# A four-layer cross-attention block on Trainium2: the last two experts tile by tile, and token tile 0 ahead of tile 1 into the second attention

### What is the reference?

```python
# layer 1, feed-forward: 8 experts of 512 hidden, all computed, gates of the top 2
h = gelu(einsum('th,ehi->tei', xt, W1) + b1)
o = einsum('tei,eih->teh', h, W2) + b2
y = einsum('te,teh->th', gates, o)
# layer 2, attention: 16 heads of 64, context of 256
lat, c = layernorm(latents), layernorm(context)
q = lat @ Wq;  k, v = split(c @ Wkv)
attn = softmax(clip(q @ k.T * 64**-0.5, -11, 11))
out = (attn @ v) @ Wo + bo
# layer 3, attention: one head of 128
q, k, v = texto @ Wq + bq, imagen @ Wk + bk, imagen @ Wv + bv
out = softmax(q @ k.T * scale) @ v
```

### What does the change do?

It makes each of the last two experts in one product group per token tile, tile 0 of both first, and adds each to `x` by itself. Statistics, normalising and turning of layer 2's input are done per token tile. The queries come in five tiles: one and one step of the attention, then two, two and two, each for one token tile only, and `Q2H`, `Q2L` are laid out by attention step. The first tile of values, made ahead of the experts before, and the other three are made around the start of the attention. The eight experts' share of the rounding of layer 2's feed-forward weights is put under six. Keys and values of layer 3 are made behind the attention, in float32 where they were float16 halves, and the filler matmuls there go from 13 to 8.

```diff
+QUERY_TILES = [(0, 1), (1, 1), (2, 2), (4, 2), (6, 2)]     # (first attention step, steps)
...
-    o += [("norm", "f1"), ("k_low", 0), ("k", 3), ("norm_end", "f1"), ("v", 0)] + turn("f1")
-    o += [..., ("k_low", 3), ("v_low", 0), ("w1_low", 2), ("w1_low", 3), ("piece_low", 5)]
+    o += [("norm", "f1"), ("k_low", 0), ("k", 3), ("norm_end", "f1")] + turn("f1")
+    o += [..., ("k_low", 3), ("w1_low", 2), ("w1_low", 3), ("piece_low", 5)]
...
-    early = (2, 2, 2, 2, 3, 3, 3, 0)
-    for e in range(E):
-        o += [("h", u) for u in (2 * e + 3, 2 * e + 4) if u < NU] + [("o", e)] + ... + weight_ops(early[e])
-        o += ... + weight_ops(early[e] and 2)
-
-    o += [("exp_table", 0), ("v", 1), ("v", 2), ("v", 3), ("k3", 0), ("v3", 0), ("add_o", E - 1)]
-
-    o += [("norm", "a2"), ("v_low", 1), ("norm_end", "a2"), ("v_low", 2)] + turn("a2") + [("v_low", 3)] + [("k3_low", 0), ("bq", 0)]
-    o += [("q", 0), ("q", 1), ("s", 0), ("e", 0), ("q", 2), ("s", 1)]
+    early, late = (2, 2, 3, 3, 3, 3, 0, 0), (2, 2, 2, 2, 3, 3, 0, 0)
+    ahead = [[u for u in (2 * e + 3, 2 * e + 4) if u < NU] for e in range(E)]
+    ahead[E - 3], ahead[E - 2] = ahead[E - 3] + ahead[E - 2], []
+    for e in range(E - 2):
+        o += [("h", u) for u in ahead[e]] + [("o", e)] + ... + weight_ops(early[e])
+        o += ... + weight_ops(late[e])
+    o += [("exp_table", 0), ("last_o", (E - 2, 0)), ("add_o", E - 3), ("last_o", (E - 1, 0)), ("add_last_o", (E - 2, 0)), ("last_o", (E - 2, 1)), ("add_last_o", (E - 1, 0))]
+    o += [("stats", ("a2", 0)), ("norm", ("a2", 0)), ("last_o", (E - 1, 1)), ("add_last_o", (E - 2, 1)), ("v", 0), ("norm_end", ("a2", 0)), ("turn", ("a2", 0)), ("v", 1)]
+    o += [("add_last_o", (E - 1, 1)), ("stats", ("a2", 1)), ("norm", ("a2", 1)), ("v_high", 0), ("v_low", 0), ("q", 0), ("norm_end", ("a2", 1))]
+    o += [("v_high", 1), ("v_low", 1), ("q", 1), ("s", 0), ("turn", ("a2", 1)), ("e", 0), ("v", 2), ("v_high", 2), ("q", 2), ("s", 1), ("v_low", 2)]
     for n in range(NI + 3):
-        o += [("s", n + 2)] * (n + 2 < NI) + [("e", n + 1)] * (n + 1 < NI) + [("p", n)] * (n < NI) + [("q", n + 3)] * (n + 3 < NC)
+        o += [("s", n + 2)] * (n + 2 < NI) + [("e", n + 1)] * (n + 1 < NI) + [("p", n)] * (n < NI) + [("v", 3), ("v_high", 3), ("v_low", 3)] * (n == 0) + [("q", n + 2)] * (n in (1, 2))
...
     o += [("quant_x", (j, i, i + 1)) for i in (1, 2) for j in range(TT)] + [("norm", ("f2", j)) for j in range(TT)]
+    o += [("k3", 0), ("v3", 0), ("bq", 0)]
...
     # GpSimd, TensorE and VectorE, by token tile
+                    if n[0] == "a2":
+                        j = slice(n[1], n[1] + 1)
+                        g.tensor_tensor(RSTD[:, j], VAR[:, j], MHALF[:, 0:1], ALU.pow).then_inc(EV["rstd_ready"], 1)
...
+                if step == "add_last_o":
+                    e, j = k
...
+                    V.scalar_tensor_tensor(col(X, j), b[:, 0:D], G[:, j, e:e + 1], col(X, j), ALU.mult, ALU.add).then_inc(EV["last_added"], 1)
...
+                if step == "last_o":
+                    e, j = k
...
+                    for m in range(M1):
+                        u, h = (e * M1 + m) // HU % NH, m % HU * T + j * P
+                        mm(b, HF[:, u, h:h + P], w2(e, m), start=m == 0, stop=False)
+                    fill(add_bias(b, "b2", rows=SEL[:, e * P:(e + 1) * P]), "last_o", k)
                 if step == "q":
...
-                    for i in range(2):
-                        c = AT["L2q"][0] + (2 * k + i) * P
-                        z = mm(b[:, i * T:(i + 1) * T], STAGE[:, c:c + P], QTF[:, :], start=True, stop=True)
+                    for i in range(2 * n):
+                        c = AT["L2q"][0] + (2 * (first % NC) + i) * P
+                        z = mm(col(b, i), STAGE[:, c:c + P], col(QTF, half), start=True, stop=True)
...
                 if step == "m3":
-                    fill(product(b[:, 0:T], wh("L3q"), wl("L3q"), K3H[:, :], K3L[:, :]), "m3", 0)
+                    c = AT["L3q"][0]
+                    fill(mm(b[:, 0:T], STAGE[:, c:c + D], K3F[:, :], start=True, stop=True), "m3", 0)
                 if step == "bias3":
-                    fill(product(until_free("bias3", 0)[:, 0:T], BQH[:, :], BQL[:, :], K3H[:, :], K3L[:, :]), "bias3", 0)
+                    fill(mm(until_free("bias3", 0)[:, 0:T], BQF[:, :], K3F[:, :], start=True, stop=True), "bias3", 0)
...
-FILLERS = {("turn", ("f2", 0)): [(13, None, 0)], ...
+FILLERS = {("turn", ("f2", 0)): [(8, None, 0)], ...
```

More of the change, by code:

```diff
@@ L153, in order_of_steps @@
     o += [("k", 0), ("k", 1)] + both("add_base0") + [("norm", "a1"), ("k", 2), ("norm_end", "a1")]
-    o += [("norm", "f1"), ("k_low", 0), ("k", 3), ("norm_end", "f1"), ("v", 0)] + turn("f1")
-    o += [("k_low", 1), ("k_low", 2), ("logits1", 0), ("route", "1"), ("f1_halves", 0), ("h", 0), ("h", 1), ("h", 2), ("k_low", 3), ("v_low", 0), ("w1_low", 2), ("w1_low", 3), ("piece_low", 5)]
+    o += [("norm", "f1"), ("k_low", 0), ("k", 3), ("norm_end", "f1")] + turn("f1")
+    o += [("k_low", 1), ("k_low", 2), ("logits1", 0), ("route", "1"), ("f1_halves", 0), ("h", 0), ("h", 1), ("h", 2), ("k_low", 3), ("w1_low", 2), ("w1_low", 3), ("piece_low", 5)]
@@ L158, in order_of_steps @@
     fill = [range(6 + 2 * e, min(8 + 2 * e, len(PIECES))) for e in range(E)]
-    early = (2, 2, 2, 2, 3, 3, 3, 0)
-    for e in range(E):
-        o += [("h", u) for u in (2 * e + 3, 2 * e + 4) if u < NU] + [("o", e)] + [("w1", e + 4)] * (e + 4 < E) + [("piece", i) for i in fill[e]] + weight_ops(early[e])
-        o += [("w1_low", e + 4)] * (e + 4 < E) + [("piece_low", i) for i in fill[e]] + ([("add_o", e - 1)] if e else []) + weight_ops(early[e] and 2)
-    o += [("exp_table", 0), ("v", 1), ("v", 2), ("v", 3), ("k3", 0), ("v3", 0), ("add_o", E - 1)]
@@ L166, in order_of_steps @@
-    o += [("norm", "a2"), ("v_low", 1), ("norm_end", "a2"), ("v_low", 2)] + turn("a2") + [("v_low", 3)] + [("k3_low", 0), ("bq", 0)]
-    o += [("q", 0), ("q", 1), ("s", 0), ("e", 0), ("q", 2), ("s", 1)]
+    early, late = (2, 2, 3, 3, 3, 3, 0, 0), (2, 2, 2, 2, 3, 3, 0, 0)
+    ahead = [[u for u in (2 * e + 3, 2 * e + 4) if u < NU] for e in range(E)]
+    ahead[E - 3], ahead[E - 2] = ahead[E - 3] + ahead[E - 2], []
+    for e in range(E - 2):
+        o += [("h", u) for u in ahead[e]] + [("o", e)] + [("w1", e + 4)] * (e + 4 < E) + [("piece", i) for i in fill[e]] + weight_ops(early[e])
+        o += [("w1_low", e + 4)] * (e + 4 < E) + [("piece_low", i) for i in fill[e]] + ([("add_o", e - 1)] if e else []) + weight_ops(late[e])
@@ L227, in tiles_of @@
         return [(("o", k), ("expert_added", k + 1))]
+    if step == "last_o":
+        e, j = k
+        return [(("last_o", k), ("last_added", TT * j + e - (E - 2) + 1))]
     if step == "q":
@@ L246, in tiles_of @@
     if step == "k3":
-        return [(("k3", 0), ("k3_low", 1))]
+        return [(("k3", 0), ("k3_ready", 1))]
     if step == "v3":
@@ L275 @@
 SCALED = [(_s, _k) for _s, _k in ORDER if _s in ("abs_x", "abs_h")]
-NORMED = [(_n, _j) for _s, _n in ORDER if _s == "norm_end" and _n not in ("c", "a1") for _j in range(TT)]
+NORMED = [_k for _s, _n in ORDER if _s == "norm_end" and _n not in ("c", "a1") for _k in ([(_n, 0), (_n, 1)] if isinstance(_n, str) else [_n])]
 NORMED += [_k for _s, _k in ORDER if _s == "center"]
@@ L296, in bank_in_attention @@
         return 2 * (k[0] % 2) + k[1]
-    return {"q": lambda: 4 + k % 2, "av": lambda: 4 if k < NI - 1 else 0, "turn_o": lambda: 5, "proj": lambda: 6 + k, "turn_w": lambda: 1 + k}.get(name, lambda: None)()
+    return {"v": lambda: (6, 7, 6, 6)[k], "q": lambda: (4, 5, 7, 7, 7)[k], "av": lambda: 4 if k < NI - 1 else 0, "turn_o": lambda: 5, "proj": lambda: 6 + k, "turn_w": lambda: 1 + k}.get(name, lambda: None)()
 def place_tiles():
@@ L321 @@
         FILL_NO[_tile] = _filled[_tile[0]]
-FILLERS = {("turn", ("f2", 0)): [(13, None, 0)], ("turn_h", 0): [(7, "u2_used", TT), (7, "fp4_scaled", TT + 1)], ("turn", ("a3", 0)): [(4, None, 0)],
+FILLERS = {("turn", ("f2", 0)): [(8, None, 0)], ("turn_h", 0): [(7, "u2_used", TT), (7, "fp4_scaled", TT + 1)], ("turn", ("a3", 0)): [(4, None, 0)],
             ("turn_p3", 0): [(4, None, 0)], ("turn", ("f3", 0)): [(5, None, 0)], ("logits3", 0): [(2, None, 0)], ("turn_f3", (0, 0)): [(2, None, 0)],
@@ L382, in flamingo_core @@
         KTH, KTL = sb("keysT_hi", [P, NJ, T], F16), sb("keysT_lo", [P, NJ, T], F16)
-        K3H, K3L = (sb(n, [P, T], F16) for n in ("keys3T_hi", "keys3T_lo"))
-        M3F, B3F, V3F = (sb(n, [P, T], F32) for n in ("query_keys3", "bias_keys3", "values3"))
-        BQH, BQL = sb("query_bias3_hi", [P, P], F16), sb("query_bias3_lo", [P, P], F16)
+        K3F, M3F, B3F, V3F = (sb(n, [P, T], F32) for n in ("keys3T", "query_keys3", "bias_keys3", "values3"))
+        BQF = sb("query_bias3", [P, P], F32)
         words = E * EXPERT_COLS
@@ L409, in flamingo_core @@
         AT3 = STAGE[:, AT["L2k"][0]:AT["L2k"][0] + TT * N3].rearrange("p (a b) -> p a b", a=TT)
```

(74 more changed lines are left out.)

### What did one profiled run look like?

How to read it: one execution, slowest core, us unless ns; L and a number is a source line. 1 busy time by engine, 2 the same in 40 slices (tenths; PEclk the granted TensorE clock), 3 DMA queues, 4 the chain that set the end, 5 groups by cost and what they waited for, 6 DMA issues and landing times.

```text
span 138.1 us, 2743 instructions; the slowest of 8 cores (136.9 to 138.1 us)
## 1 busy us (share of the span) xinstructions
PE 102.5 (74%) x977; PEld 76.2 (55%) x977; DVE 103.6 (75%) x334; ACT 75.2 (54%) x173; POOL 13.5 (10%) x39
## 2 busy tenths in 40 slices
PE   0154752689899999999786667949878568779883
PEld 0132431466769999996554656849625226345362
DVE  0766987779698769985747889797896996765961
ACT  3369465225699865463767968874415132324540
POOL 7531001021000000000100000000040001203000
PEclk9999999999999999999999999999999999999999
DMA  4899999996000000000000000000000000000001
GB/s 93 134 272 277 338 316 322 344 325 235 0 0 0 0 5 0 0 0 7 0 0 0 5 0 5 0 0 5 0 0 2 5 0 2 0 0 0 0 11 31
DMA packets 3281, 9.44 MB, mean 68 GB/s; under 512 B 500, under 2 KB 1268, under 8 KB 3268
## 3 DMA queue, kind: packets, MB, share of 16 engines
q1 hardware_dynamic: 3268, 9.26, 22.5%
HBM read 9.13 MB, written 0.13 MB: 67 GB/s over the span
## 4 chain that ended last, share of the span: by engine, by line
PE 42%; DVE 34%; ACT 14%; issue 6%; DMA 2%; POOL 1%; DVEq 0%; ACTq 0%
PE bank L1317 11%; PE bank L1168 5%; PE bank L1182 5%; PE bank L1169 4%; PE bank L1170 4%; DVE experts L1059 4%; ACT experts L665 3%; PE bank L1327 2%; ACT experts L672 2%; DMA x_in<-x_dram 2%; DVE stats L751 2%; DVE weights_lo L894 2%; PE bank L1454 2%; DVE experts L1065 1%; PE bank L1343 1%
## 5 line engine op out<-in xcount | busy, mean ns | idle before, releaser
L1317 PE MATMUL bank<-experts,hidden 128*128 128x128 f32 x128 | 16.4, 279 | 0.0
L645 ACT ACTIVATE hidden<-bank,vectors 128x256 f32<-128x256 f32 x32 | 12.4, 483 | 6.3 <-PE bank L1170 6.2
L1317 PEld LDWEIGHTS bank<-experts,hidden 128*128 128x128 f32 x128 | 15.6, 192 | 0.2
L1192 PE MATMUL bank<-zeros 128*128 128x512 f16 x49 | 12.2, 379 | 1.8 <-DVE fp_hidden L1098 1.6
L1182 PE MATMUL bank<-identity,normed 128*128 128x128 f32 x14 | 4.1, 352 | 12.0 <-DVE normed L884 9.7
L1059 DVE TENSOR_TENSOR experts<-experts 128x1024 f16<-128x1024 f32 (+1 forms) x9 | 9.9, 1104 | 0.9 <-ACT experts L672 0.9
L1182 PEld LDWEIGHTS bank<-identity,normed 128*128 128x128 f32 x14 | 2.1, 151 | 14.7 <-issue 6.0
L1356 PE MATMUL bank<-values_one_hi,experts 128*128 128x65 f16 x64 | 6.6, 194 | 4.2 <-DVE experts L1065 4.2
L539 POOL TENSOR_TENSOR tail_rstd<-tail_var_eps,minus_half 128x2 f32<-128x2 f32 x6 | 4.1, 696 | 55.7 <-DVE tail_var_eps L850 55.7
L665 ACT ACTIVATE experts<-bank 128x512 f32<-128x512 f32 x16 | 8.7, 601 | 1.0 <-PE bank L1343 1.0
L541 POOL TENSOR_TENSOR rstd<-var_eps,minus_half 128x2 f32<-128x2 f32 x5 | 3.7, 746 | 52.0 <-DVE var_eps L859 32.3
(11 more groups left out here) (286 smaller groups left out, 309.9 us busy)
## 6 DMA issues: line engine op xcount, KB each, us to landing
experts<-experts_dram SPq DMA_DIRECT2D x8, 512.0 KB, 12.8
weights_stage<-weights_dram SPq DMA_DIRECT2D x3, 512.0 KB, 8.2
weights_stage<-weights_dram SPq DMA_DIRECT2D x1, 832.0 KB, 19.4
weights_stage<-weights_dram SPq DMA_DIRECT2D x1, 640.0 KB, 18.8
fp_weight_rows<-fp_rows_dram SPq DMA_DIRECT2D x1, 576.0 KB, 17.3
weights_stage<-weights_dram SPq DMA_DIRECT2D x1, 424.0 KB, 6.0
weights_stage<-weights_dram SPq DMA_DIRECT2D x1, 196.0 KB, 18.1
bias_rows<-bias_rows_dram SPq DMA_DIRECT2D x1, 131.2 KB
```

The costliest lines, as they stand in the source:

```text
L645: z = a.activation(HF[:, k % NH, i * T:(i + 1) * T], b[:, i * T:(i + 1) * T], ACT.Gelu, bias=VEC[:, m:m + 1], scale=1.0)
L1192: mm(b[:, :], ZERO[:, 0:P], ZERO[:, :], start=True, stop=True)
L1317: mm(col(b, j), HF[:, u, h:h + P], w2(k, m), start=m == 0, stop=False)
```

### How long did it take before?

| | |
|---|---|
| time, median of 3 runs | 139.88 us (139.77 to 140.61) |
| profiled execution | time 139.99 us, span 138.1 us (cores 136.9 to 138.1) |
| granted TensorE clock, the eight cores | 0.997 to 1.0 |
| busy share of the span | TensorE 74%, VectorE 75%, ScalarE 54%, GpSimd 10% |
| chain that ended last | TensorE 42%, VectorE 34%, ScalarE 14%, issue 6%, DMA 2% |

### Did it help?

About level: a run takes 0.42% less time than it did.

The changed kernel took 139.25 us (median of 20 runs, 138.85 to 139.60) against 139.75 us before (20 runs, 139.32 to 140.61): a ratio of 0.9958, 95% interval 0.9949 to 0.9968. It is 0.5 us faster, where 137.4 us was forecast.

The account below looks back on a forecast made before the run. Between experts and second-layer attention a serial chain, not one engine, was taken to hold the kernel. 139.9 - 4.0 (3.4 first scores, 0.6 value eviction) + 1.5 given back = 137.4 us, range 135.8 to 139.4.

Parts of the forecast that it names:

- the giving back: Inside the second-layer attention: moved value evictions and a fifth query tile were charged 1.5 us against the 4.0 us gained.
- A serial chain bounds the entry, and starting it from token tile 0 shortens it: Between experts and second-layer attention: engines take turns for 6.8 us; starting from tile 0 brings first scores 3.4 us earlier.
- The first value tile ahead of the experts costs 0.6 us: Ahead of the expert phase: the values' first eviction stood on the path; moving it away gains another 0.6 us.
- Some 3.7 us of VectorE work meets 2.2 us of idle time, so 1.5 us is given back: Inside the second-layer attention: moved VectorE work of 3.7 us exceeds the ramp's 2.2 us idle, costing 1.5 us.
- The third attention's keys and values cost nothing behind the attention: Behind the second-layer attention: this work goes where TensorE ran filler products, so nothing was charged.
- The strongest way to the other side: Experts and attention: no moved eviction fits idle time and VectorE delays tile 0 by 1 us; 0.7 us loss, 140.6 us.

### Why was the prediction wrong?

**The forecast.** It said 137.4 us: 4.0 us off the entry into the second attention, 1.5 us given back inside it. Measured were 139.25 us, 0.5 us below the kernel before. The step that failed is the giving back: 4.1 us went back and not 1.5, of which 1.4 us is a term that the forecast did not have.

**The main cause** of the missing time is that term, TensorE's clock. The change brought TensorE to the scores of the fifth attention step before their queries were ready. It idled 1.94 us, and behind that stretch the granted clock fell from 1.00 to 0.50 on six of eight cores, in a place where TensorE was on the path: eight float32 matmuls took 1.64 us, not 1.16 us. With nothing but seven filler matmuls put into the idle stretch the clock stayed at 1.00 on every core and the kernel took 137.89 us (0.9861 of before, 0.9843 to 0.9880), so the clock cost 1.4 us, where 1.9 us were missing. The changed kernel's own cores say the same: at the end of the attention's last step the two whose clock did not fall there were 1.36 us ahead of the mean of the six others. The Trainium skill, "TensorE: Matmul & The Clock Gate", Part 1, says that the throttled state is the default and that activity releases it, with 1.2 and 2.4 GHz as the two states; by that rule, the trace agrees: the level fell behind the idle stretch on six of eight cores, and on none once the stretch was filled.

**Step by step.**

- "A serial chain bounds the entry, and starting it from token tile 0 shortens it": right. In the mean of the cores it took 6.87 us from the last expert product to the first scores before and 3.22 us after; 3.4 us of saving were forecast and 3.65 us came. That the two are so close is partly luck, since the parts missed both ways. Tile 0's sum was put 1.0 us ahead of the last product's end, and its second product ended 2.0 us ahead; from the last expert product to the first query projection it took 4.30 us before and 1.56 us after. The projection was put at 0.5 us for 1.96 us, which is the time of two query tiles. Only the first of them stood ahead of the first scores, for 1.1 us. From the start of the projection to the first scores, eviction (the copy out of PSUM) and residue included, it took 2.56 us before and 1.66 us after, 0.9 us less.
- "The first value tile ahead of the experts costs 0.6 us": right in kind, low in size. With that tile put back alone, the kernel with fillers went from 137.89 to 138.79 us; the experts began 1.06 us later, and the first scores came at 65.84 us, not at 65.00. The eviction's 0.60 us had been counted, and not the tile's matmuls, which stood on the chain just ahead of it for 0.66 us. In all the first scores came 4.9 us earlier, 4.0 us forecast.
- "Some 3.7 us of VectorE work meets 2.2 us of idle time, so 1.5 us is given back": this is the term whose size failed. 2.7 us were given back before the clock took anything: 1.65 us up to the first heads (the scaled output of the first attention step) and 1.06 us up to the second. The 3.7 us do not come out of the parts that were named, three residues of values at 0.68 us and one of queries at 0.69 us, which make 2.7. In the trace the work that moved behind the first scores is about 2.5 us of VectorE (three residues of values and 0.4 us of queries), so hardly any of it found room in idle time; up to the first heads VectorE's busy time grew from 6.35 to 7.99 us, by as much as the way. With fillers and with two of the four value tiles left out, the way from the first scores to the first heads was 9.19 us, near the 9.09 us before the change, and the kernel took 136.55 us: these two tiles are 1.55 of the 1.65 us. Why idle time elsewhere did not take them is not shown by a run. A likely reason is that a step of the attention passes to and fro between ScalarE (exponentials, cast), VectorE (clip, residue) and TensorE, and a piece put into this chain lengthens it. The chain of the changed kernel does pass through an eviction of values for 0.49 us and through TensorE's product of another value tile for 0.77 us, and just ahead of the stall ScalarE and VectorE were about equally full, 3.90 and 3.83 of 4.40 us. How the 1.55 us divide among the three engines stays open.
- The 1.06 us between the first and the second heads come from the late fourth and fifth query tiles. With both made one step earlier, the way from first to second heads was 2.28 us (2.29 before the change), but the first heads came 0.89 us later: most of that loss moved with the tiles. This order also left no long idle stretch, kept the clock at 1.00 there without fillers, and took 137.38 us (0.9824 of before, 0.9808 to 0.9840).
- "The third attention's keys and values cost nothing behind the attention": the trace agrees. From the eighth heads to the end of the span it is 41.6 us on the slowest core before and 41.7 us after (96.46 to 138.1 and 95.64 to 137.3). The clock fell on cores 1, 3, 6 and 7 between 100 and 108 us, where fillers had gone from 13 to 8; three of them still took 41.6 us, and core 1, not the slowest, took 42.0.
- The strongest way to the other side, in which VectorE holds tile 0 back by 1 us under the experts, did not happen: VectorE waited 0.65 us for the last product of tile 0. Its other half, that none of the moved work fits into idle time, came close.

The sum in measured terms: 4.9 less 1.65, less 1.06, leaves 2.2 us, near the 2.0 us that the kernel with fillers gained; less 1.4 for the clock, some 0.8 us are left, and 0.5 us were measured. Without the clock's fall the time was 137.89 us, near the forecast, but by two misses that nearly cancel: 4.9 us gained for 4.0, and 2.7 us given back for 1.5.

What stays open: why cores 1 and 6 kept the full clock behind an idle stretch of the same 1.94 us. No run here tells it, and elsewhere too the length of an idle stretch did not tell alone whether a core's clock fell. Also not shown is what the clock would cost behind another idle stretch.

### What carries over to other kernels?

When work is pulled forward on an engine, look for the next point at which that engine will now arrive early and stand: its old waits were spread, and one that grows can cost the clock in addition to itself. Price moved work on the engines that hand the chain to and fro, and not against one engine's idle time over the whole stretch: here nearly all of it was paid. A few filler matmuls in the suspected stretch are a cheap test of whether the clock is part of a loss.

### What did the runs show of the hardware?

- Behind 1.94 us of idle TensorE inside a busy phase the granted clock fell from 1.00 to 0.50 on six of eight cores. Behind 1.42 us in the kernel before, at the same place, behind 1.60 us later in the attention of both kernels, and behind 0.73 and 1.03 us with the queries earlier it stayed at 1.00. The length of the idle stretch alone does not sort the cases: with zeros written beside the normalising ahead of the experts, the clock fell behind 1.55 us on core 1 and stayed behind 2.56 and 2.64 us on cores 0 and 6.
- The granted clock of the profile does not always tell TensorE's pace. Ahead of the experts, in 28 to 32 us of the changed kernel, it reads 1.00 on core 2 and 0.50 on core 3, and on both the same float16 matmuls of 128x256 start 0.21 us apart; they come to 0.11 us apart at 33.2 us on core 2 and at 32.0 us on core 3. In the kernel before, where it reads 1.00 on every core, they also start 0.21 us apart from 28 us on, and on five cores come to 0.11 us between 30 and 33 us. So for the first 33 us the row of the clock neither shows that TensorE ran at full pace nor singles out cores that ran slower. The timeline of TensorE, core 2 and then core 3:

```profile
30.32 0.42 PE L1184 MATMUL bank<-normed_ctxT_hi,weights_hi 128*128 128x256 f16 x1
30.53 0.42 PE L1185 MATMUL bank<-normed_ctxT_hi,weights_lo 128*128 128x256 f16 x1
```

```profile
30.30 0.42 PE L1184 MATMUL bank<-normed_ctxT_hi,weights_hi 128*128 128x256 f16 x1
30.52 0.42 PE L1185 MATMUL bank<-normed_ctxT_hi,weights_lo 128*128 128x256 f16 x1
```

- GpSimd's two memsets (0.95 us each) beside VectorE's normalising made its two operations last 1.89 us in place of 0.60; with the memsets moved under the experts the loss was gone. The Trainium skill, "SBUF — State Buffer", section "Who interferes with whom", names a port pair that VectorE and GpSimd share; the durations agree with that, though no run here shows the port itself.
